# Half-array scores, four column groups for the product with V, and a shorter softplus series in a decoder layer

**Profiler page.** How to read it: one execution, slowest core, us unless ns; L and a number is a source line. 1 busy time by engine, 2 the same in 40 slices (tenths; PEclk the granted TensorE clock), 3 DMA queues, 4 the chain that set the end, 5 groups by cost and what they waited for, 6 DMA issues and landing times. The chain is left out here.

```text
span 1226.7 us, 19137 instructions
## 1 busy us (share of the span) xinstructions
PE 940.1 (77%) x5658; PEld 673.1 (55%) x5659; DVE 766.2 (62%) x1517; ACT 540.9 (44%) x1400; POOL 589.1 (48%) x324
## 2 busy tenths in 40 slices
PE   6577778768777877899999989987204999999920
PEld 2233334334433434577777777766204999999920
DVE  4498988998898987477877878777500111111136
ACT  3456435643753553365656656565101222332211
POOL 0569897888879996123223132230075222222146
PEclk9599789889988998899999999999656999999975
DMA  3920330041024201667667576670651111111123
GB/s 107 345 77 2 108 120 3 0 188 54 2 73 174 59 15 38 170 175 179 155 154 184 134 177 156 154 184 1 204 177 57 35 35 38 35 37 34 34 64 105
DMA packets 94002, 124.00 MB, mean 101 GB/s; under 512 B 27652, under 2 KB 85400, under 8 KB 93832
## 3 DMA queue, kind: packets, MB, share of 16 engines
q1 hardware_dynamic: 83928, 112.35, 31.9%
q0 software_dynamic: 4096, 6.57, 1.9%
q10 hardware_dynamic: 5936, 4.57, 1.1%
HBM read 94.71 MB, written 28.75 MB: 101 GB/s over the span
## 5 line engine op out<-in xcount | busy, mean ns | idle before, releaser
L891 PE MATMUL y_ps<-hb,ident 128*128 128x400 f32 x512 | 229.6, 587 | 106.8 <-POOL hb L516 101.2
L508 POOL TENSOR_TENSOR hb<-w,Bs 128x1600 f32<-128x1600 f32 x64 | 230.6, 3604 | 46.5 <-DVE w L791 42.6
L891 PEld LDWEIGHTS y_ps<-hb,ident 128*128 128x128 f32 x512 | 105.4, 219 | 219.5 <-POOL hb L516 139.1
L633 ACT ACTIVATE dA<-w,decay 128x400 f32<-128x400 f32 x256 | 142.0, 587 | 158.7 <-DVE hb L765 106.3
L1211 ACT ACTIVATE prob<-prob,nmx 100x361 f32<-100x361 f32 x256 | 150.6, 590 | 120.1 <-DVE nmx L1298 120.1
L1779 ACT ACTIVATE hT<-hT_ps,b1c 128x128 f32<-128x128 f32 x256 | 69.6, 383 | 224.1 <-PE hT_ps L1962 224.1
L516 POOL TENSOR_TENSOR hb<-hb,Cs 128x800 f32<-128x800 f32 x64 | 129.8, 2028 | 60.7 <-DVE hb L757 60.6
L1285 DVE CUSTOM_DVE_ANT_0 prob<-s_ps,early 100x361 f32<-100x361 f32 x256 | 126.0, 529 | 51.9 <-PE s_ps L1425 48.6
L1752 POOL COPY early<-w 128x2048 f32 x32 | 60.6, 1897 | 160.9 <-PE hT_ps L1962 160.9
L1962 PEld LDWEIGHTS hT_ps<-scratch,early 128*128 128x128 f32 x1024 | 122.1, 196 | 3.4 <-issue 1.9
L1962 PE MATMUL hT_ps<-scratch,early 128*128 128x128 f32 x1024 | 122.6, 279 | 1.3 <-DVE scratch L1898 1.3
(11 more groups left out here) (229 smaller groups left out, 1383.7 us busy)
## 6 DMA issues: line engine op xcount, KB each, us to landing
k<-k_parts SPq DMA_DIRECT2D x128, 180.5 KB, 5.0
Bs<-bc_rows SPq DMA_DIRECT2D x16, 800.0 KB, 4.6
Cs<-bc_rows SPq DMA_DIRECT2D x16, 800.0 KB, 6.4
k_parts<-k_sb SPq DMA_DIRECT2D x64, 180.5 KB, 2.4
w<-in_L_ffn_W SPq DMA_DIRECT2D x16, 512.0 KB, 7.0
w<-in_L_ffn_W SPq DMA_DIRECT2D x8, 1024.0 KB, 12.5
q<-q_parts SPq DMA_DIRECT2D x64, 100.0 KB, 3.3
early<-in_ctxT SPq DMA_DIRECT2D x16, 361.0 KB, 3.4
```

Of the source, the lines that this page charges most:

```text
L508: pool.tensor_tensor(hb[:, V % HB_RING:V % HB_RING + 2], du[:, q % 2, half(gp)].unsqueeze(1).to_broadcast(shape), Bs[:, n:n + 2].unsqueeze ...
L633: ins = act.activation(dA[V % 2][:, i * QT:(i + 1) * QT], delta[:, q % 2, g], ACT.Exp, scale=decay[:, g, n:n + 1])
L891: ins = pe.matmul(y_ps[i][:, 0:QT], ident[:], hb[:, V % HB_RING, i], start=False, stop=(n == STATES - 1))
```

**Timings so far.**

- median of 3 runs: 1225.39 us (1224.91 to 1229.31)
- profiled execution: 1228.34 us, its span 1226.7 us
- busy in the span: PE 940.1, PE weight loads 673.1, DVE 766.2, ACT 540.9, POOL 589.1 us
- stretch 30 to 480 us (most of stage A): DVE 390.65 of 450.00 us, PE 338.40, POOL 370.09
- stretch 510 to 850 us (most of stage B): PE 308.12 of 340.00 us, DVE 261.04, ACT 199.17, POOL 84.64
- stretch 940 to 1226.7 us (most of stage C): PE 232.72 of 286.70 us

**Computes.**

```python
# 16 sequences of 100 tokens, width 256; 16 heads of 16; 361 keys a sequence
delta = jax.nn.softplus(dt @ w_dt.T + b_dt)                     # 1600 x 512
y = _selective_scan(xs, delta, A, Bm, Cm, Dp)                   # 16 states
...
logits = jnp.einsum('bhqd,bhkd->bhqk', qh, kh) / jnp.sqrt(16.0)
logits = logits + mask * -1000000000.0
attn = jax.nn.softmax(logits, axis=-1)
out = jnp.einsum('bhqk,bhkd->bhqd', attn, vh)
```

**Change tried.** The series becomes (ROOT*e + LEFT)^2, made by ACT as a Square, plus REST, times e: one DVE operation where there were two. The scores take 64 rows a head: q and k of the heads of an even block of 32 stand on partitions 0 to 63, those of the odd block on 64 to 127, and a step's heads alternate between the two. q is loaded double-buffered in this order and `qm` with its POOL work goes away. In the product with V the four heads of a step now write four groups of 32 columns in turn, where two pairs shared two groups. The columns of wq and wk are regrouped as they are loaded, and wq is loaded and scaled later.

```diff
-SERIES = [(-1.0) ** (k + 1) / k for k in range(3, 0, -1)]
+ROOT = math.sqrt(1.0 / 3.0)
+LEFT, REST = -0.25 / ROOT, 1.0 - 3.0 / 16.0
...
-                act.activation(du[:, q % 2, half(gp)], tmp[:, half(gp)], ACT.Copy, scale=SERIES[0]).then_inc(third_ready, 1)
+                act.activation(du[:, q % 2, half(gp)], tmp[:, half(gp)], ACT.Square, scale=ROOT,
+                               bias=left[:]).then_inc(square_ready, 1)
...
-                if part < 2:
-                    dve.wait_ge(third_ready, r + 1)
-                    if part:
-                        dve.wait_ge(series_step, 2 * r + part)
-                    dve.scalar_tensor_tensor(out=series, in0=series, scalar=SERIES[part + 1], in1=e,
+                if part == 0:
+                    dve.wait_ge(square_ready, r + 1)
+                    dve.scalar_tensor_tensor(out=series, in0=series, scalar=REST, in1=e,
                                              op0=ALU.add, op1=ALU.mult).then_inc(series_step, 1)
...
-            softplus_parts = {17: (0, 0), 18: (0, 1), 19: (0, 2), 20: (0, 3), 21: (1, 0), 22: (1, 1), 23: (1, 2), 24: (1, 3)}
-            first_parts = {3: 0, 6: 1, 7: 2, 8: 3}
+            softplus_parts = {17: (0, 0), 18: (0, 1), 19: (0, 2), 22: (1, 0), 23: (1, 1), 24: (1, 2)}
+            first_parts = {3: 0, 6: 1, 7: 2}
...
-            dve.tensor_scalar(bq[:], bq[:], 0.25, None, ALU.mult).then_inc(q_scaled, 1)
-            dve.tensor_scalar(wq[:], wq[:], 0.25, None, ALU.mult).then_inc(q_scaled, 1)
...
+                if V == 2 * STATES:
+                    dve.wait_ge(wq_loaded, 16 * HALVED)
+                    dve.tensor_scalar(bq[:], bq[:], 0.25, None, ALU.mult).then_inc(q_scaled, 1)
+                    dve.tensor_scalar(wq[:], wq[:], 0.25, None, ALU.mult).then_inc(q_scaled, 1)
...
+def load_halved(sp, w, w_dram, bias, bias_dram, loaded):
+    for c in range(DC):
+        for u in range(2):
+            sp.dma_start(w[:, c, u * P:(u + 1) * P].rearrange("p (w r) -> p w r", r=BLOCK),
+                         w_dram[c * P:(c + 1) * P].rearrange("p (w u r) -> p u w r", u=2, r=BLOCK)[:, u]).then_inc(loaded, 16)
...
-        q4 = sb("q4", [P, PAIRS, STEPS], F32R)
+        q4 = sb("q4", [P, 2, PAIRS, STEPS], F32R)
-        qm = sb("qm", [P, 2, HEADS, STEPS], F32R)
...
-            def load_q(seq, b):
-                wait(sp, qm_ready, seq.count(1, 1))
+            def load_q(seq, s, b):
+                wait(sp, s_full, seq.count(HEADS))
                 alone(sp)
-                for m, part in enumerate((0, 0, 1, 1)):
-                    sp.dma_start(q4[m * PAIR:(m + 1) * PAIR].bitcast(F32),
-                                 q_parts[part, :, bass.ds(b * STEPS, STEPS)].rearrange("(t r) n -> r t n", r=PAIR)
-                                 ).then_inc(q_loaded, 16)
+                for u in range(2):
+                    for m, part in enumerate((0, 0, 1, 1)):
+                        at = u * PARTS * HD + m * HD
+                        sp.dma_start(q4[at:at + HD, s].bitcast(F32),
+                                     q_parts[part, u * P:(u + 1) * P, bass.ds(b * STEPS, STEPS)]
+                                     .rearrange("(t r) n -> r t n", r=HD)).then_inc(q_loaded[s], 16)
...
-                for i in range(PAIR // HD):
-                    ins = pool.tensor_scalar(
-                        qm[:, s].rearrange("p (t i) n -> p i t n", i=PAIR // HD)[:, i], q4[:].bitcast(F32),
-                        head_rows[:, i:i + 1], None, ALU.mult)
-                ins.then_inc(qm_ready, 1)
...
-                head = HG * j + h
-                pe.matmul(s_ps[h % 2][0:STEPS, 0:KEYS_EVEN], qm[:, s, head], k4[:, s, head * HD // PAIR],
+                u, w, i = h % 2, 2 * (j // 2) + h // 2, j % 2
+                rows, at = slice(u * PARTS * HD, (u + 1) * PARTS * HD), 2 * w + i
+                pe.matmul(s_ps[u][0:STEPS, 0:KEYS_EVEN], q4[rows, s, at], k4[rows, s, at],
                           start=True, stop=True).then_inc(s_full, 1)
...
-                c, at = jj // 2, PAIR * 2 * (jj % 2)
+                c, i = jj // 2, jj % 2
                 for n, (_, rows) in enumerate(KCH):
-                    for i in range(2):
-                        for m in range(2):
-                            pair, h = 2 * jj + m, 2 * m + i
-                            ins = pe.matmul(o_ps[at + PAIR * m:at + PAIR * (m + 1), c * STEPS:(c + 1) * STEPS],
-                                            v[0:rows, s, n, pair, i:i + 2].rearrange("p a r -> p (a r)"),
-                                            pT[0:rows, j % 2, n, h * STEPS:(h + 1) * STEPS],
-                                            start=(n == 0 and i == 0), stop=(n == len(KCH) - 1 and i == 1))
+                    for h in range(HG):
+                        ins = pe.matmul(o_ps[PAIR * h:PAIR * (h + 1), c * STEPS:(c + 1) * STEPS],
+                                        v[0:rows, s, n, HG * c + h, i:i + 2].rearrange("p a r -> p (a r)"),
+                                        pT[0:rows, j % 2, n, h * STEPS:(h + 1) * STEPS],
+                                        start=(n == 0 and i == 0), stop=(n == len(KCH) - 1 and i == 1))
```

More of the change, by code:

```diff
@@ L14 @@
+import math
 from contextlib import ExitStack
@@ L310, in stage_a @@
         limit = sb("limit", [P, 1])
+        left = sb("left", [P, 1])
         diag = sb("diag", [P, G, P])
@@ L324, in stage_a @@
         w_in_loaded, w_loaded, lora_loaded = sem("w_in_loaded"), sem("w_loaded"), sem("lora_loaded")
+        wq_loaded = sem("wq_loaded")
         xT_loaded = [sem(f"xT_loaded{i}") for i in range(2)]
@@ L336, in stage_a @@
         bc_loaded = [sem(f"bc_loaded{i}") for i in range(CHUNKS)]
-        abs_ready, exp_ready, third_ready, log_ready, small_ready = (
-            sem("abs_ready"), sem("exp_ready"), sem("third_ready"), sem("log_ready"), sem("small_ready"))
+        abs_ready, exp_ready, square_ready, log_ready, small_ready = (
+            sem("abs_ready"), sem("exp_ready"), sem("square_ready"), sem("log_ready"), sem("small_ready"))
         series_step, log_patched = sem("series_step"), sem("log_patched")
@@ L360, in stage_a @@
         fold_bank = [y_ps[0], y_ps[1], halves[2], halves[3], misc[0], misc[1], misc[0], misc[1]]
-        NUM_SMALL, NUM_W = 7, 3
+        NUM_SMALL = 7
         def by_pool(V):
@@ L451, in _ @@
             sp.dma_start(w_out[:], dram["w_outT"].rearrange("(g p) n -> p g n", p=P)).then_inc(w_loaded, 16)
-            sp.dma_start(wq[:], dram["L0_xattn_wq"].rearrange("(c p) n -> p c n", p=P)).then_inc(w_loaded, 16)
-            sp.dma_start(bq[:], dram["bq"]).then_inc(w_loaded, 16)
             load_xT(1)
@@ L458, in _ @@
             sp.dma_start(x1[:], dram["x"].rearrange("s t d -> t s d")).then_inc(x_loaded, 16)
+            load_halved(sp, wq, dram["L0_xattn_wq"], bq, dram["bq"], wq_loaded)
             sp.wait_ge(consts, 1)
@@ L485, in _ @@
             pool.memset(limit[:], SERIES_BELOW).then_inc(consts, 1)
+            pool.memset(left[:], LEFT).then_inc(consts, 1)
             pool.wait_ge(zeroed, 1)
@@ L594, in softplus_exp @@
                 if q:
-                    act.wait_ge(series_step, 2 * (r - 1))
+                    act.wait_ge(series_step, r - 1)
                 act.activation(tmp[:, half(gp)], delta[:, q % 2, half(gp)], ACT.Abs).then_inc(abs_ready, 1)
@@ L598, in softplus_exp, with softplus_square @@
                 act.activation(tmp[:, half(gp)], tmp[:, half(gp)], ACT.Exp, scale=-1.0).then_inc(exp_ready, 1)
-            def softplus_third(q, gp):
+            def softplus_square(q, gp):
                 act.wait_ge(exp_ready, 2 * q + gp + 1)
@@ L637, in _ @@
             act.preload_act_table_set("silu_and_others")
-            act.wait_ge(consts, 3)
+            act.wait_ge(consts, 4)
             for j in range(G):
@@ L645, in _ @@
                 copy_v(0, g)
-            for part in (softplus_exp, softplus_third, softplus_log, softplus_small):
+            for part in (softplus_exp, softplus_square, softplus_log, softplus_small):
                 part(0, 0)
             softplus_exp(0, 1)
-            softplus_third(0, 1)
+            softplus_square(0, 1)
             act.wait_ge(decay_ready, 1)
@@ L684, in _ @@
                     if at in (15, 20):
-                        softplus_third(q + 1, (15, 20).index(at))
+                        softplus_square(q + 1, (15, 20).index(at))
                     if at in (16, 21):
@@ L735, in softplus @@
                 e, series, v = tmp[:, half(gp)], du[:, q % 2, half(gp)], delta[:, q % 2, half(gp)]
-                if part < 2:
-                    dve.wait_ge(third_ready, r + 1)
-                    if part:
-                        dve.wait_ge(series_step, 2 * r + part)
-                    dve.scalar_tensor_tensor(out=series, in0=series, scalar=SERIES[part + 1], in1=e,
+                if part == 0:
+                    dve.wait_ge(square_ready, r + 1)
+                    dve.scalar_tensor_tensor(out=series, in0=series, scalar=REST, in1=e,
```

(63 more changed lines are left out.)

**After the run.** The edit hardly moved the run time (-0.4%).

The changed kernel takes 1222.84 us (median of 20 runs, 1211.10 to 1234.41), the kernel before 1226.11 us (20 runs, 1222.88 to 1230.33). The ratio is 0.996, with a 95% interval of 0.9941 to 0.998: a gain of 0.4%, where 1191 us were forecast. Two of the 20 runs (1232.01 and 1234.41 us) fell in a slower state and are left out of the ratio. The scatter from run to run has grown, and the longer runs tend to be those with the lower mean clock of TensorE (0.892 at 1211.10 us, 0.880 at 1227.21 us). The profiled execution took 1213.86 us; it is one of the faster ones.

What follows compares the result with a forecast made beforehand. DVE was taken to set the pace in the softplus stage; in attention TensorE was busy 308.12 of 340 us, with DVE's work beneath. 1225 - 12 (softplus) - 22 (attention) = 1191 us, range 1172 to 1209.

Steps and rivals of the forecast that it cites:

- the term for the scores: Attention stage: a 0.57 us pair takes some 0.15 us less over two row groups; counted with V in 22 us.
- strongest way to end slower: Attention stage: half-row scores at plain float32 rate, about 0.3 us more per pair, some 40 us; kernel near 1240 us.
- Column groups for V: Attention stage: a step's 24 V instructions fall from 1.23 to some 0.75 us; counted with scores in 22 us.
- Softplus: Softplus stage: one of two series operations goes from eight halves, 13.5 us, of which 12 us counted on DVE's path.
- The transfers of q and k: Attention stage: loading q in eight transfers has a whole sequence to land; no cost counted.
- POOL's masked q: Attention stage: off the path, as POOL idles most of the stage; its removal gives nothing.

**Why the prediction was wrong.**

**The main cause.** Score products over 64 of TensorE's 128 rows bring its granted clock down from 2.4 to 1.2 GHz in spells in the attention stage, and while it is down every product of that stage takes longer. With these products put back to 128 rows, and nothing else (each then sums the scores of two heads), the changed kernel took 1205.9 us instead of 1222.8 us. With all of them on the same 64 rows (half of the heads then get another head's scores), so that pairs take as long as with 128 rows (0.56 and 0.58 us), it took 1240.8 us. The time goes in the attention stage: fifteen sequences took 308.4 us with 128 rows, 318.6 in the profile of the change and 343.0 with the same 64 rows. So it is not simply that TensorE spends less time working: at the full clock it was busy for 23.6 of the 25 us before its clock fell with the same 64 rows (94%), and for 243.2 of 275 us with 128 rows (88%), where the clock stayed (one spell, at 545 to 550 us, is left there). How much there is to do plays some part, as far as mean clocks tell: 0.882 in the change, 0.887 with five extra products a sequence and 0.891 with V products of 0.92 us a step, against 0.896 with 128-row scores. In the profile of the change the clock was 0.82 to 0.93 in four of the 20-us stretches of that stage; in the kernel before it was 1.00 throughout its steady part.

The Trainium skill, "TensorE: Matmul & The Clock Gate", section "What's actually happening", says that a hardware block sets the clock by how busy TensorE has been recently. These runs agree that there are two levels, but by the profile's busy time the busier kernel was the one whose clock fell (94% against 88% at the full clock). What decides here is the measurement. What exactly about a half-row product counts too little, the idle rows or the switches between 64 and 128 rows, the runs don't tell. Zeros as data don't seem to be it: the kernel before with the new V products alone multiplies masked q, half of whose rows are zero, and keeps 1.00.

**The step that failed** is the term for the scores: a pair over two row groups takes 0.15 us less, and that counted as a gain. The size was right (0.41 instead of 0.57 us; the forecast's 0.6 us a step has one pair in it, where a step has two), but it bought nothing even at the full clock: a sequence takes 20.70 us in the kernel before with the V products alone in four groups, 20.56 us in the changed kernel with 128-row scores, and the three sequences that the change ran at the full clock from 636.9 to 699.0 us took 20.7 us each. A part goes at once to a wait of 0.2 us before the transposes; the rest, as I read it, falls where DVE is the one that is late. Against that stood the loss of the clock, about 17 us by the medians (14 by the two ratios to the kernel before, 0.996 and 0.9845), which the forecast did not have. Its strongest way to end slower named the half-row products, but by a slower rate of theirs; at the full clock they have no slower rate (two on the same rows take 0.56 us, two over 128 rows 0.57), they slow down their neighbours.

**Column groups for V: right, and under-sized.** The forecast had a step's products fall from 1.23 to some 0.75 us; they take 0.72 us. It counted 22 us in the attention stage for V and scores together. The V part alone, in the kernel before, gives 21.3 us (1205.34 against 1226.62). That V alone brings what was counted for both is chance. The forecast's 22.3 us for a sequence and 17.9 us of DVE work in it were a little high, too: the reciprocals give 21.95 us, DVE's busy time in 540 to 720 us (141.2 of 180 us) gives 17.2; neither is a term of its sum.

**Softplus: right, a little over-sized.** The forecast had 12 us for one of two series operations. Alone it gives 8.3 us (1218.35 against 1226.62; 5.6 to 11.8 by the interval). DVE's sum over series, patch and maximum fell from 60.0 to 46.0 us in the change, as priced, but the patch now waits 3.1 us for ScalarE, and the price of 1.687 us an operation was a mean with waits in it: in the kernel before, these operations take 0.96 to 3.43 us, with a median of 0.98, and the long ones stand while GpSimd is at work (see the last section). Such waits need not go away with an operation: the maximum and add behind the patch went from 1584 to 2601 ns.

**The transfers of q and k: missed.** The forecast had a whole sequence for q to land, which holds in the steady part. The first k of the stage has none: written to 16 partitions at a time, where it was 32, its transfers end later (over the whole kernel a median of 7.5 us to landing, 5.0 us before), and the first scores stand for 6.3 us. From the last product of stage A's gating (473.3 us, before 483.0) to the first reciprocal it is 53.1 us, before it was 47.5. The other profiles agree: in the four other kernels with the new transfers the first scores wait 6.4 to 6.7 us for k and that stretch takes 54.1 to 57.7 us; in the two with the old transfers they wait 1.0 and 1.1 us and it takes 46.2 and 45.9. That, as an estimate, is most of why the changed kernel with 128-row scores stands at 1205.9 us: the two parts that pay add up to 1226.6 - 8.3 - 21.3 = 1197.0 us (they were not run together), 8.9 us below it, and its stretch is 7.9 us longer than with the V products alone (54.1 against 46.2). No run took the transfers alone.

**POOL's masked q: right, as far as seen.** The forecast gave its removal nothing. POOL's busy time fell from 589.1 to 513.6 us, and nothing shows that this brought time: the V groups gave their 21.3 us with the masked q in place. No run took it out alone.

So the sum is: softplus -8, V groups -21, half rows +17, and +9 that is left over, of which the profiles show 6 to 7 us as the wait for the first k; together -3 us (1222.84 against 1226.11). Each term is a difference of medians and open by some microseconds, and the left-over is what makes the sum close.

**What to carry to other kernels.**

A product that uses less of TensorE's array is not judged by its own duration alone: look at the granted clock of the stretch before and after, and test with the same product over all rows. When two savings feed the same wait, time each alone; here one of them held all of the gain, and the bundle hid that. The first k had no slack here, double-buffered or not: price the landing of a load's first round apart, where nothing runs ahead of it.

**What the runs showed of the hardware.**

- Half-row products cost the clock: from 1.00 to 0.86 in 50-us stretches where all score pairs used the same 64 rows, at a pair time of 0.56 us; with 128 rows, at 0.58 us, the clock stayed at 1.00 from 550 to 825 us.
- Side by side in two row groups, two 64-row products take 0.41 us; 128-row ones after each other take 0.57 us, 64-row ones on the same rows 0.56 us. After a 64-row pair the next full-height weight load stands for about 0.2 us (32 such waits in 180 us; 16 with 128-row scores in the changed layout, none shown in the kernel before).
- Four 32-column groups bring 24 instructions down to 0.72 us from 1.23 us. In an order in which two heads' groups alternate and then the other two, they took 0.92 us.
- Two DVE operations of softplus traded their durations without a change of their own in the kernel: the predicated copy went from 2543 to 1382 ns, the maximum and add behind it from 1584 to 2601 ns (means). The timelines show what they meet: one that starts while an operation of GpSimd is under way ends some 0.9 us after it, one that starts between two of them takes about 1 us. Before, the copy at 123.56 us fell into GpSimd's operation from 122.56 to 126.13 us and took 3.49 us, the maximum and add at 128.68 us took 0.95. After, the copy at 230.38 us took 1.02 us, and the maximum and add at 234.05 us fell into GpSimd's operation from 233.06 to 236.62 us and took 3.42.
